# Two attention layers on one core: k and q steps in pairs of batches, norm's scale in the weights

## The edit

All steps of layer 1 for q and k, and the v product, get a batch count `n`: batches 0 and 1, 2 and 3, 4 and 5 go as one instruction of 512 columns on each engine (the Exp of k, which has a bias for each batch, stays one for each batch); 6 and 7 stay single. The norm's scale is no longer multiplied into `rstd`; it is multiplied into `a` (as rows and columns), `a_bias` and `wvo`. For the set of batch 0, epsilon is added by a matmul into the bank of the gather; the other sets keep `add_eps`. Batch 1 goes from plain to split products. The lists of all engines are ordered anew, the bank tables with them, and some steps change engine: copies of the transposed probabilities (`pT_copy`) are all on ScalarE, `q_shift` is all on GpSimd, `q_normal` of batches 4 and 5 is on VectorE, val copies are 4 and 4 (6 and 2 before).

```diff
-    PLAIN = 2
+    PLAIN = [0]
+    EPS_SETS = [0]
+    BQ_SET = len(STAT_SETS)
...
+        def several(t, b, n):
+            return t[:, b:b + n, :].rearrange("p b l -> p (b l)")
...
+            def make_eps():
+                pool.memset(eps_rows[:, :], 0.0).then_inc(pool_set, 1)
+                pool.wait_ge(pool_set, 1)
+                pool.memset(eps_rows[:, 0:P - P % 3].rearrange("p (h k) -> p h k", k=3)[:, :, 2], EPS * (L // 2) / GC).then_inc(eps_ready, 1)
...
-            def q_shift(b):
-                pool.tensor_tensor(grouped(q[:, b, :]), grouped(q[:, b, :]), over_heads(q_max[:, b, :]),
-                                   ALU.subtract).then_inc(qsh_ready_pool, 1)
+            def q_shift(b, n=1):
+                pool.tensor_tensor(grouped(several(q, b, n)), grouped(several(q, b, n)), over_heads(several(q_max, b, n)),
+                                   ALU.subtract).then_inc(qsh_ready, 1)
...
+            def a_scaled():
+                dve.scalar_tensor_tensor(out=a_full[:, :], in0=square(GR_PS), scalar=vec(GNS), in1=a_plain[:, :],
+                                         op0=ALU.mult, op1=ALU.mult).then_inc(a_scaled_ready, 1)
+
+            def h_norm(b):
+                dve.tensor_scalar(hT[:, b, :], xT_all[:, b, :], mv[:, b, 0:1], rstd[:, b:b + 1], ALU.subtract,
+                                  ALU.mult).then_inc(h_ready, 1)
...
-            def set_scales(n):
-                a, z = STAT_SETS[n]
-                dve.tensor_tensor(gn_a[:, a:z], rstd[:, a:z], vec(GNS).to_broadcast([P, z - a]),
-                                  ALU.mult).then_inc(scales_ready, 1)
...
+            def q_turn(b, n=1):
+                dve.transpose(several(q, b, n), several(qc, b, n)).then_inc(qt_ready, 1)
+
+            def q_maxima(b, n=1):
+                dve.tensor_reduce(several(q_max, b, n), grouped(several(q, b, n)), AX_X, ALU.max).then_inc(qmax_ready, 1)
+
+            def k_max(b, n=1):
+                dve.tensor_reduce(neg_kmax[:, b:b + n], wide(KT_PS[b], n).rearrange("p (b l) -> p b l", b=n), AX_X, ALU.max,
+                                  negate=True).then_inc(kmax_ready, 1)
...
+            def q_product(b, n=1):
+                split_product(wide(QT_PS[b], n), w1_hi[:, 0:C], w1_lo[:, 0:C], several(x1T_hi, b, n),
+                              several(x1T_lo, b, n)).then_inc(qT_done, 1)
```

TensorE's list, where layer 1 begins and ends:

```diff
+            p_transposes(4)
+            pe.wait_ge(x1T_ready, 2)
+            pe.wait_ge(pT_ready, 4)
+            att_product(3)
+            pe.wait_ge(x1T_lo_ready_dve, 3)
+            q_product(0, 2)
+            pe.wait_ge(u_lo_ready, 7)
+            s_product(6)
+            kT_product(0, 2)
+            pe.wait_ge(pn_ready_pool, 5)
+            p_transposes(5)
+            pe.wait_ge(pT_ready, 5)
+            pe.wait_ge(x1T_lo_ready_dve, 4)
+            q_product(2, 2)
+            kT_product(2, 2)
...
+            m_product(3)
+            m_product(5)
+            pe.wait_ge(ctx_ready, 8)
+            m_product(6)
+            m_product(7)
+            pe.wait_ge(m_ready, 5)
+            y_product(3)
+            pe.wait_ge(m_ready, 6)
+            y_product(5)
+            pe.wait_ge(m_ready, 7)
+            pe.wait_ge(qT_ready, 5)
+            y_product(6)
+            pe.wait_ge(m_ready, 8)
+            y_product(7)
```

More of the change, by code:

```diff
@@ L97, in build @@
         banks = [ctx.enter_context(nc.psum_tensor(f"bank{n}", [P, 512], F32)) for n in range(8)]
[L98 to L101, removed]
+        A_PS = 2
+        AB_PS = 4
+        WVO_PS = 2
+        VB_PS = 0
         YB_PS = 0
[L103 to L114, removed]
+        GR_PS = 1
+        GATHER_PS = [0, 3, 5, 7, 1]
+        U_PS = [6, 1, 7, 4, 6, 3, 7, 1]
+        S_PS = [3, 7, 2, 0, 4, 6, 2, 1]
+        VAL_PS = [6, 6, 5, 4, 2, 5, 2, 7]
+        ATT_PS = [1, 2, 3, 3, 4, 3, 2, 6]
+        KT_PS = [0, 0, 7, 0, 4, 0, 2, 1]
+        QT_PS = [5, 0, 4, 0, 6, 0, 0, 6]
+        V_PS = [5, 0, 0, 0, 3, 0, 7, 0]
+        KTR_PS = [6, 0, 5, 0, 5, 0, 7, 5]
+        CTX_PS = [3, 1, 4, 0, 6, 1, 5, 4]
+        M_PS = [3, 1, 5, 2, 3, 4, 7, 1]
+        Y_PS = [7, 3, 4, 3, 6, 0, 5, 2]
         REST_PS = 5
@@ L196, in _ @@
             sp.wait_ge(y_ready, 4)
-            store(7)
[L198 to L205, removed]
+            store(4)
+            sp.wait_ge(y_ready, 5)
+            store(3)
+            sp.wait_ge(y_ready, 6)
+            store(5)
+            sp.wait_ge(y_ready, 7)
+            store(6)
+            sp.wait_ge(y_ready, 8)
+            store(7)
             sp.wait_ge(stored, 16 * B)
@@ new lines, in _ @@
+            h_low(6)
+            pool.wait_ge(s_inv_ready, 5)
+            normal_probs(4)
+            pool.wait_ge(s_inv_ready, 6)
+            normal_probs(5)
+            pool.wait_ge(s_inv_ready, 7)
+            normal_probs(7)
+            pool.wait_ge(qmax_ready, 1)
+            q_shift(0, 2)
+            pool.wait_ge(s_inv_ready, 8)
+            normal_probs(6)
+            pool.wait_ge(qmax_ready, 2)
+            q_shift(2, 2)
+            pool.wait_ge(x1T_hi_ready_dve, 3)
+            x1T_low(5)
@@ new lines, in k_exp_t, with v_copy, k_copy @@
+            def k_exp_t(b, n=1):
+                for i in range(n):
+                    e = act.activation(kT_exp[:, b + i, :], wide(KT_PS[b], n)[:, i * L:(i + 1) * L], ACT.Exp,
+                                       bias=neg_kmax[:, b + i:b + i + 1], accum_out=k_sum[:, b + i:b + i + 1])
+                e.then_inc(kexp_ready, 1)
+            def v_copy(b, n=1):
+                act.activation(several(v1, b, n), wide(V_PS[b], n), ACT.Copy).then_inc(v_ready, 1)
+            def k_copy(b, n=1):
+                act.activation(several(k_exp, b, n), wide(KTR_PS[b], n), ACT.Copy).then_inc(k_ready, 1)
@@ L466, in _ @@
+            act.wait_ge(u_done, 3)
+            u_high(1)
+            act.wait_ge(val_done, 5)
+            val_copy(1)
+            act.wait_ge(h_ready, 6)
+            h_high(5)
+            act.wait_ge(u_done, 4)
+            u_high(3)
+            act.wait_ge(pT_done, 1)
+            pT_copy(0)
+            act.wait_ge(smax_ready, 2)
+            s_exp(2)
             act.wait_ge(u_done, 5)
-            u_high(3)
-            act.wait_ge(u_done, 6)
             u_high(4)
             act.wait_ge(smax_ready, 3)
-            s_exp(2)
@@ L506, in _ @@
-            k_exp_t(4)
-            act.wait_ge(qsh_ready_pool, 1)
-            q_exp(1)
-            act.wait_ge(v_done, 4)
-            v_copy(2)
-            q_bias(4)
+            s_exp(1)
+            act.wait_ge(x1T_ready, 1)
+            x1T_high(0)
+            h_high(7)
+            act.wait_ge(u_done, 6)
+            u_high(5)
+            act.wait_ge(smax_ready, 4)
+            s_exp(3)
+            act.wait_ge(pT_done, 2)
+            pT_copy(2)
+            act.wait_ge(u_done, 7)
+            u_high(7)
@@ L512, in _ @@
+            act.wait_ge(pT_done, 3)
+            pT_copy(1)
+            act.wait_ge(smax_ready, 5)
+            s_exp(4)
+            act.wait_ge(smax_ready, 6)
+            s_exp(5)
+            act.wait_ge(pT_done, 4)
+            pT_copy(3)
+            act.wait_ge(x1T_ready, 3)
+            x1T_high(1)
+            act.wait_ge(u_done, 8)
+            u_high(6)
+            act.wait_ge(pT_done, 5)
+            pT_copy(4)
             act.wait_ge(smax_ready, 7)
             s_exp(7)
-            act.wait_ge(ktr_done, 2)
@@ new lines, in _ @@
+            v_copy(0, 2)
+            act.wait_ge(ktr_done, 1)
+            k_copy(0, 2)
+            act.wait_ge(kmax_ready, 2)
+            k_exp_t(2, 2)
+            act.wait_ge(x1T_ready, 6)
+            x1T_high(4)
+            act.wait_ge(qsh_ready, 1)
+            q_exp(0, 2)
+            act.wait_ge(qsh_ready, 2)
+            q_exp(2, 2)
+            act.wait_ge(pT_done, 8)
+            pT_copy(6)
+            k_copy(2, 2)
+            act.wait_ge(qT_done, 3)
+            q_bias(4, 2)
+            act.wait_ge(kmax_ready, 3)
@@ L540, in _ @@
+            k_exp_t(4, 2)
+            act.wait_ge(val_done, 7)
+            val_copy(7)
+            act.wait_ge(m_done, 1)
+            m_copy(0)
+            v_copy(2, 2)
+            act.wait_ge(val_done, 8)
+            val_copy(6)
             act.wait_ge(ktr_done, 3)
-            k_copy(2)
-            act.wait_ge(kmax_ready, 4)
-            k_exp_t(5)
+            k_copy(4, 2)
+            m_copy(1)
+            act.wait_ge(qsh_ready, 3)
+            q_exp(4, 2)
             act.wait_ge(x1T_ready, 7)
@@ L585, in _ @@
+            act.wait_ge(v_done, 5)
+            v_copy(4, 2)
+            act.wait_ge(qT_done, 5)
+            q_bias(6)
+            act.wait_ge(ktr_done, 4)
+            k_copy(7)
+            act.wait_ge(kmax_ready, 5)
+            k_exp_t(6)
+            act.wait_ge(qsh_ready, 4)
+            q_exp(7)
+            act.wait_ge(ktr_done, 5)
+            k_copy(6)
+            act.wait_ge(m_done, 4)
+            m_copy(4)
+            act.wait_ge(qsh_ready, 5)
+            q_exp(6)
```

(283 more changed lines are left out.)

1000 lines of the change are left out of this document (277 added, 723 removed).

## The computation

```python
# layer 0: group norm, one-headed attention over the 256 positions, residual
h = group_norm(x, groups=32, eps=1e-5) * gn_scale + gn_bias
q, k, v = h @ wq + bq, h @ wk + bk, h @ wv + bv
attn = softmax(q @ k.T * C ** -0.5)            # over 256 keys
x1 = (attn @ v) @ wo + bo + x
# layer 1: linear attention with 8 heads of 16 channels, residual
q, k, v = split(x1 @ w_qkv + b_qkv)
q = softmax(q, over the 16 channels of a head)
k = softmax(k, over the 256 positions)
context = k.T @ v                              # per head
y = x1 + ((q @ context) @ w_out + b_out) * sigmoid(gamma) + beta
```

## Baseline

| | |
|---|---|
| time, median of 3 | 61.57 us |
| profiled execution: time / span of the profile | 62.16 us / 60.3 us |
| TensorE (PE) busy | 54.2 us, 90% |
| VectorE (DVE) busy | 53.4 us, 89% |
| ScalarE (ACT) busy | 36.9 us, 61% |
| GpSimd (POOL) busy | 34.6 us, 57% |
| chain that ended last | PE 44%, DVE 38%, DMA 7% |

### Profiler output for the unedited kernel

How to read it: one execution, slowest core, us unless ns; L and a number is a source line. 1 busy time by engine, 2 the same in 40 slices (tenths; PEclk the granted TensorE clock), 3 DMA queues, 4 the chain that set the end, 5 groups by cost and what they waited for, 6 DMA issues and landing times.

```text
span 60.3 us, 1137 instructions
## 1 busy us (share of the span) xinstructions
PE 54.2 (90%) x365; PEld 49.4 (82%) x365; DVE 53.4 (89%) x172; ACT 36.9 (61%) x119; POOL 34.6 (57%) x59
## 2 busy tenths in 40 slices
PE   4999959799899999998799999999999999999800
PEld 4969939599599999885799999997988989999500
DVE  3367769999999999999999999999999999999920
ACT  1713006069577099998453799996729999954100
POOL 4885308724999400999070967499589209870000
PEclk9999999999999999999999999999999999999999
DMA  0689710000000000000000000000202000000383
GB/s 0 190 259 290 238 70 0 0 0 0 5 0 11 0 0 0 0 5 0 0 0 0 0 0 11 0 0 0 87 0 87 0 0 0 0 0 16 127 268 126
DMA packets 2742, 2.70 MB, mean 45 GB/s; under 512 B 304, under 2 KB 2608, under 8 KB 2736
## 3 DMA queue, kind: packets, MB, share of 16 engines
q1 hardware_dynamic: 2592, 2.49, 12.8%
q10 hardware_dynamic: 144, 0.14, 0.7%
HBM read 1.58 MB, written 1.05 MB: 44 GB/s over the span
## 4 chain that ended last, share of the span: by engine, by line
PE 44%; DVE 38%; DMA 7%; SPq 5%; issue 1%
PE bank L1100 7%; DMA xT_all<-in_x 7%; PE bank L1121 6%; PE bank L1045 5%; DVE neg_smax L648 5%; SPq L169 5%; PE bank L1105 5%; DVE hT L628 4%; PE bank L1046 4%; PE bank L1047 4%; PE bank L1094 4%; PE bank L1129 4%; DVE vals L642 3%; PE bank L1116 3%; DVE y_all L724 3%; PE bank L1126 3%
## 5 line engine op out<-in xcount | busy, mean ns | idle before, releaser
L256 POOL TENSOR_TENSOR probs<-probs,s_inv 128x512 f32<-128x512 f32 x7 | 7.8, 1115 | 4.9 <-DVE s_inv L651 4.9
L394 ACT ACTIVATE probs<-bank,neg_smax 128x256 f32<-128x256 f32 x16 | 7.4, 473 | 3.4 <-DVE neg_smax L648 3.3
L1100 PE MATMUL bank<-probsT,vals 128*128 128x256 f32 x32 | 8.2, 384 | 0.0
L271 POOL TENSOR_TENSOR q<-q,q_max 128x256 f32<-128x256 f32 x7 | 4.3, 623 | 5.6 <-DVE q_max L692 5.5
L1045 PE MATMUL bank<-x1T_hi,w_hi 128*128 128x256 f32 x16 | 5.8, 362 | 0.6 <-DVE x1T_lo L676 0.6
L1100 PEld LDWEIGHTS bank<-probsT,vals 128*128 128x128 f32 x32 | 5.6, 189 | 0.6
L602 DVE BATCH_NORM_STATS2 stats<-xT_all 128x6 f32<-128x256 f32 x8 | 3.2, 406 | 2.8 <-DMA xT_all<-in_x 2.8
L267 POOL TENSOR_TENSOR q<-q,q_inv 128x256 f32<-128x256 f32 x8 | 4.9, 621 | 1.1 <-DVE q_inv L702 1.0
L648 DVE TENSOR_REDUCE neg_smax<-bank 128x2 f32<-128x512 f32 x8 | 5.4, 680 | 0.0
L250 POOL TENSOR_TENSOR rstd<-mv,neg_half 128x2 f32<-128x2 f32 (+1 forms) x5 | 3.4, 676 | 3.4 <-DVE mv L620 3.4
L264 POOL TENSOR_TENSOR y_all<-x1T,y_bias 128x256 f32<-128x256 f32 x6 | 3.8, 631 | 2.4 <-DVE x1T L669 2.3
(11 more groups left out here) (118 smaller groups left out, 179.3 us busy)
## 6 DMA issues: line engine op xcount, KB each, us to landing
xT_all<-in_x SPq DMA_DIRECT2D x8, 128.0 KB, 3.2
out_y<-y_all SPq DMA_DIRECT2D x8, 128.0 KB, 1.8
one_s<-in_w_one SPq DMA_DIRECT2D x1, 256.0 KB, 4.0
qk_s<-in_w_qk ACTq DMA_DIRECT2D x1, 134.0 KB, 2.8
vo_s<-in_w_vo SPq DMA_DIRECT2D x1, 128.0 KB, 3.9
```

The lines of the kernel that those rows point to most:

```text
L256: pool.tensor_tensor(probs[:, b, :, :], probs[:, b, :, :], s_inv[:, b, :].unsqueeze(2).to_broadcast([P, J, L]), ALU.mult).then_inc(pn_read ...
L394: e = act.activation(probs[:, b, j, :], full(S_PS[b])[:, j, :], ACT.Exp, bias=neg_smax[:, b, j:j + 1], accum_out=s_sum[:, b, j:j + 1])
L1100: m = pe.matmul(wide(ATT_PS[b]), vals[:, b, k, :], probsT[:, b, k, :], start=(k == 0), stop=(k == J - 1))
```

## Forecast, written ahead of the run

VectorE's late feeding of TensorE was taken as the bound: 5.4 us removed from VectorE, 2.3 us added, net some 3.1 us, of which 2 us counted at the end. Forecast 59.5 us, range 57.6 to 61.9.

## On the chip

Faster: a run takes 3.7% less time than it did.

The changed kernel took 59.29 us (median of 4 runs, 59.10 to 59.51), the kernel before 61.61 us (61.06 to 61.93). The ratio is 0.963, 95% interval 0.956 to 0.971: 2.3 us faster. The profiled execution has a span of 57.3 us against 60.3 us.

What follows compares the result with a forecast made beforehand.

Steps and rivals of the forecast that it cites:

- the step from 3.1 us to 2 us at the end: Whole kernel: of 3.1 us less on VectorE, 2 us counted at the end, for overlap and TensorE's unbroken work after 29 us.
- TensorE is late because VectorE fed it late, and its own work hardly changes: TensorE's path from 29.00 to 55.89 us: its work hardly changes, so the gain must come from VectorE's part.
- The copies of transposed probabilities, 2.0 us: VectorE: three copies of transposed probabilities go to other engines, removing 2.0 us.
- Fifteen joined steps, forecast to save 1.95 us: VectorE maxima, sums and both transposes over three pairs: each joining saves about 0.13 us, about 1.95 us in all.
- The prices charged: Work added to VectorE: low part of u, normalization of q, three casts to the high part; 2.3 us in all.
- The low part of u for batch 1: VectorE: one more low part of u, adding 0.46 us.
- The normalization of q on VectorE: VectorE, batches 4 and 5: adds about 1.0 us, like the normalization of probs.
- The three casts to the high part: VectorE: three casts to the high part, adding 0.8 us.
- The rival, that the pairs start late and the two engines wait for each other up to 63 us,: Last third: first k and q products stand behind layer 1 scores, delaying layer 2; 63 us; slower by over 2%: 0.16.

## Review

### Why the time came out as forecast, and where the sum did not

The forecast was 59.5 us and faster; measured were 59.29 us. The direction was right, and so was the mechanism in the main: VectorE feeds TensorE earlier. The sum that gave the size was not right in its terms: of the gains one held, one was about five times too large and one was missing, and of the prices one was not paid and one was twice as high. That the sum came within 0.2 us of the measured time is in part luck: these errors partly offset each other, VectorE's busy time fell by 2.1 us and not by the forecast 3.1 us, and the step from 3.1 us to 2 us at the end was a guess without a price.

**The main cause.** TensorE's work is the same in both kernels (45 us, counted from the matmul records at 0.111 us for 256 columns of a pass), and from 29 us to its end it is short of work for only 1.9 us of 28.2 us before and 1.3 us of 25.5 us after, so most of the difference lies in how much is done by then. By this count it had done 18.8 us of work at 29 us before and 21.0 us after: a lead of 2.2 us against a measured gain of 2.3 us (61.61 to 59.29 us). Two parts of the change carry that lead, each shown by undoing it alone in the new order: with the three copies of transposed probabilities back on VectorE the kernel took 61.21 us (lead at 29 us down by 1.3 us), and with the statistics of batch 7 again ahead of the first normalization it took 59.96 and 60.67 us in two runs (lead down by 1.1 us). In the order of the kernel before neither is shown to gain anything: the copies moved alone gave a ratio of 0.999, the statistics moved alone 0.5 us or nothing, with 0.3 us of lead. The lead at 29 us is not all that counts: 1.4 us of work that nothing reads, added to VectorE's list at 44 us, left it at 21.0 us and still cost 0.9 us.

**TensorE is late because VectorE fed it late, and its own work hardly changes.** Right: the work is 45.1 and 45.2 us, and the copies put back on VectorE alone took 1.3 us of the lead. Joined products on TensorE, ScalarE and GpSimd, split again, took 59.17 us, no difference from 59.29.

**The copies of transposed probabilities, 2.0 us.** Right in size in the new order: putting them back cost 1.9 us. But the forecast took the term as VectorE's busy time alone, and that is not why it paid. The same copies moved to ScalarE in the kernel before gained nothing (ratio 0.999, 0.994 to 1.004): VectorE then idled 0.50 and 0.55 us for TensorE at the places where the first two had been. The move and the new order pay together.

**Fifteen joined steps, forecast to save 1.95 us.** This is the gain that was mis-sized. All joined steps of VectorE split in two again cost 0.3 to 0.4 us (59.56 us), and its busy time rose by 0.8 us. The forecast took the saving from mean durations (two copies of 401 ns against one of 672 ns), but neighbours in the list overlap: two transpositions of 256 columns took 0.76 us together, the joined one 0.70 us. The Trainium skill's page "VectorE: DVE Perf Modes", section "The TRN2 errata — SBUF-src ops pay a fixed extra latency per instruction", advises tiles of 512 elements and more, so that a fixed cost is paid once; that agrees in direction here, with 0.06 us a step.

**The front was missing.** The forecast did not name that the first normalization stood behind a wait for the last load. It now starts at 6.95 us instead of 8.43 us, and TensorE is 1.1 us of work ahead at 10 us. The part of the chain on which the forecast rested began too late to show it, at 29 us.

**The prices charged.** Some 2.3 us of added VectorE work were subtracted. The low part of u for batch 1 was one of them; with batch 1 plain again the kernel took 59.47 us, no faster. The split saves TensorE 0.3 us and the two balance. The normalization of q on VectorE took 0.68 us, not 1.0 us. The three casts to the high part were priced at 0.8 us from a mean of 269 ns; VectorE's casts went from two in 0.5 us to five in 2.2 us, so they cost 1.7 us, a part of it waits for GpSimd.

**The rival, that the pairs start late and the two engines wait for each other up to 63 us,** did not come true: by 32 us TensorE had begun 24.0 us of work against 21.4 us before. What the late start does leave is a wait at 37 us, where TensorE needs the low part of x1 for the third pair; VectorE holds the path until then.

**What stays open.** The single undoings (copies 1.9 us, statistics of batch 7 0.7 to 1.4 us, joined steps 0.3 to 0.4 us, epsilon at most 0.3 us) add up to more than the 2.3 us gained. Either they overlap or the rest of the new order costs something; no run separates the order as a whole from the steps that it carries.

### What to carry to other kernels

Where two engines fill nine tenths of the span each, count how much work of the bounding engine is done by a moment, and read a change by that lead; here busy time and the chain's shares did not show it. Price the joining of instructions by what neighbours take back to back in the timeline, not by mean durations. Work taken from a full engine need not be worth its time: the same 2.0 us of copies were worth 1.9 us in the new order and nothing in the old one, where the engine then waited for the other. And the gain shrinks as the other engine runs out of gaps: 2.2 us more taken from VectorE brought 0.4 us, with TensorE short of work for 0.6 us only from 29 us on.

### What was not expected of the hardware

Some of VectorE's steps on SBUF data, casts and steps with two inputs, stretch while GpSimd works. In the changed kernel (start us, us, what, and in brackets the idle time before and its releaser):

```profile
24.89 1.60 DVE L657 TENSOR_TENSOR x1T_lo<-x1T,x1T_hi 128x256 fp32r<-128x256 f32 x2
25.02 1.20 POOL L273 TENSOR_TENSOR probs<-probs,s_inv 128x512 f32<-128x512 f32 x1 [0.34 <-DVE s_inv L639]
...
27.92 0.29 DVE L665 CAST x1T_hi<-x1T 128x256 fp32r<-128x256 f32 x1
...
29.95 1.04 POOL L273 TENSOR_TENSOR probs<-probs,s_inv 128x512 f32<-128x512 f32 x1 [3.73 <-DVE s_inv L639]
```

```profile
33.39 1.06 POOL L277 TENSOR_TENSOR q<-q,q_max 128x512 f32<-128x512 f32 x1
33.89 0.71 DVE L665 CAST x1T_hi<-x1T 128x256 fp32r<-128x256 f32 x1
```

The cast took 0.29 us with GpSimd idle and 0.71 us when it began within a GpSimd instruction, ending just after it; two subtractions took 1.60 us where one took 0.41 us with GpSimd idle (at 28.79 us). The transposition of 512 columns, which has one input, did not stretch: 0.70 us at 31.56 us, within the GpSimd instruction from 31.13 to 32.19 us, as at 29.12 us without one. The Trainium skill's page "SBUF — State Buffer", section "Who interferes with whom", says that VectorE and GpSimd share one pair of ports as an exclusive lock, that a cast can take this pair, and that a VectorE instruction with two SBUF inputs contends with a GpSimd instruction that reads SBUF. The trace agrees. The means that differed between the two kernels fit this: the multiplication of probs took 1.04 us in the kernel before, where it began at 39.72 us within a GpSimd instruction from 39.18 to 40.22 us, and 0.68 us now, with GpSimd idle. With VectorE's joined steps split in two, the same cast began 0.47 us later and took 0.58 us: part of the time that splitting cost was taken from such a wait. Work of 1.4 us that nothing reads, added to VectorE's list at three places, cost 0.8, 1.3 and 0.9 us; that these waits make the difference is not shown.
